# Edge attention of a four-layer graph network: who spreads head 1, who adds the sums, and the order of transposes and measures

## The edit

TensorE spreads head 1 ahead of step 1's transposes, and the products that spread a head take 128 rows (the other rows of the scores' tile are zero) where they took 8. The spread of head 0 for ScalarE stands ahead of a wait. `output` of a pair stands behind the next pair's second transpose, where it stood behind its first. Filler products on TensorE are added in steps 1, 2, 3 and 31, two ahead of the loop, and six taken away ahead of the transposes behind it. Four of five batches are normalised by VectorE into a buffer in SBUF and added to X by GpSimd. Statistics of tiles 0 to 2 are taken before the last two sums are added, and the norm is split at tile 3.

```diff
-        uvT = HT[0:40, 3900:3900 + N]
+        uv_all = HT[:, 3900:3900 + N]
+        uvT = uv_all[0:40]
+        normalised = [ROOT[:, b, :].rearrange("p (j c) -> p j c", c=32) for b in range(2)]
...
 # TensorE
-                    mm = pe.matmul(PF[0:TP, 1024 + c0:1024 + c1], ident[0:NX, 0:1].broadcast_to([NX, TP]), uvT[0:NX, c0:c1],
+                    mm = pe.matmul(PF[0:TP, 1024 + c0:1024 + c1], ident[:, 0:1].broadcast_to([128, TP]), uv_all[:, c0:c1],
...
+                def spread(h, at):
+                    for c0, c1 in ((0, 512), (512, N)):
+                        mm = pe.matmul(PF[0:TP, at + c0:at + c1], ident[:, h:h + 1].broadcast_to([128, TP]), uv_all[:, c0:c1],
+                                       start=True, stop=True)
+                    mm.then_inc(u_full, 1)
+                spread(0, 0)
                 emptied()
-                pe.wait_ge(act_free, n["a"])
-                for c0, c1 in ((0, 512), (512, N)):
-                    mm = pe.matmul(PF[0:TP, c0:c1], ident[0:NX, 0:1].broadcast_to([NX, TP]), uvT[0:NX, c0:c1],
-                                   start=True, stop=True)
-                mm.then_inc(u_full, 1)
-                stay_busy(4, 10)
+                stay_busy(4, 12)
+                idle_products = {1: 2, 2: 4, 3: 5, 31: 2}
                 def turn(i):
...
                         pe.wait_ge(gat_pt, i - 1)
+                    stay_busy(pt, idle_products.get(i, 0))
                     pe.wait_ge(gat_exp, i + 1)
...
                 for i in range(steps):
+                    if i == 1:
+                        pe.wait_ge(shift_ready, 2)
+                        spread(1, 1024)
                     turn(i)
-                    if i >= 2 and i % 2 == 0:
+                    if 3 <= i < steps - 1 and i % 2 == 1:
+                        output((i - 3) // 2)
+                    if i == steps - 2:
                         output(i // 2 - 1)
...
             def layer2_moe():
-                transposes(XN, busy=23)
+                transposes(XN, busy=17)
...
 # VectorE
-                        add_sums(i // 8 - 1, 0, 8).then_inc(gat_y, 1)
+                        b = i // 8 - 1
+                        if b >= 2:
+                            dve.wait_ge(gat_taken, b - 1)
+                        normalise(b, 0, 8, normalised[b % 2])[1].then_inc(gat_y, 1)
                 count_edges(steps - 1)
+                dve.wait_ge(gat_taken, 4)
                 dve.wait_ge(gat_turned, 5)
-                add_sums(4, 0, 6)
+                link(add_sums(4, 0, 6))
+                for t in range(3):
+                    ins = dve.bn_stats(stats[:, t, :], X[:, t, :])
+                link(ins)
+                variance(0, 3)
                 dve.wait_ge(gat_turned, 6)
                 ins = add_sums(4, 6, 8)
                 ins.then_inc(gat_taken, 1)
-                dve.wait_ge(gat_taken, 1)
+                dve.wait_ge(gat_taken, 5)
+                for t in range(3, NT):
+                    ins = dve.bn_stats(stats[:, t, :], X[:, t, :])
+                link(ins)
             def layer2_moe():
-                layer_norm(X, XN, True)
+                layer_norm(X, XN, True, measured=True, split=3)
...
 # ScalarE
-                    if i == 2:
-                        spread(1)
...
 # GpSimd
+            pool.memset(uv_all, 0.0)
...
                 pool.tensor_tensor(bent[:, i % 3, :], rising[:, i % 3, :], raw[h % 2][:, t, :], ALU.add).then_inc(bent_ready, 1)
+                if i in (18, 26, 34, NX * NT - 1):
+                    b = i // 8 - 2 if i < NX * NT - 1 else 3
+                    pool.wait_ge(gat_y, b + 1)
+                    for x, j, n_t in runs_of_tiles(b, 0, 8):
+                        ins = pool.tensor_tensor(x, x, normalised[b % 2][:, j:j + n_t], ALU.add)
+                    ins.then_inc(gat_taken, 1)
...
-            rstd()
+            rstd_parts(3)
```

More of the change, by code:

```diff
@@ L303, in build, with runs_of_tiles @@
         wn = col[:, 244:247]
+        normalised = [ROOT[:, b, :].rearrange("p (j c) -> p j c", c=32) for b in range(2)]
+        def runs_of_tiles(b, j0, j1):
+            x, j, runs = X[:, :, :].rearrange("p t (c h) -> p h t c", h=NX), j0, []
+            while j < j1:
+                h, t = divmod(8 * b + j, NT)
+                n_t = min(NT - t, j1 - j)
+                runs.append((x[:, h, t:t + n_t], j, n_t))
+                j += n_t
+            return runs
         no_edge = col[:, 240:241]
@@ L1419, in add_and_measure, with layer_norm @@
                 link(ins)
-            def layer_norm(src, dst, signal, measured=False, times=1.0, plus=1e-5):
+            def layer_norm(src, dst, signal, measured=False, times=1.0, plus=1e-5, split=NT - 1):
                 mv = col[:, 64:64 + NT * 2].rearrange("p (t s) -> p t s", t=NT)
                 if measured:
-                    variance(NT - 1, NT, times, plus)
+                    variance(split, NT, times, plus)
                 else:
@@ L1430, in layer_norm @@
                 for t in range(NT):
-                    if t == 0 or measured and t == NT - 1:
+                    if t == 0 or measured and t == split:
                         dve.wait_ge(rstd_ready, n["norm"] - (measured and t == 0))
@@ L2090, in count_edges, with normalise @@
                                       ALU.mult).then_inc(gat_pt, 1)
-                def add_sums(b, j0, j1):
+                def normalise(b, j0, j1, dst=None):
                     y = PS[0:TP, b % 2 if b < 4 else int(j0 == 0), :].rearrange("p (t c) -> p t c", c=64)
@@ L2097, in add_sums @@
                     link(dve.reciprocal(rden, den))
[L2098 to L2106, removed]
+                    if dst is None:
+                        dst = y[:, j0:j1, 0:32]
+                    return dst, dve.tensor_tensor(dst, y[:, j0:j1, 0:32], rden.unsqueeze(2).broadcast_to([TP, j1 - j0, 32]),
+                                                  ALU.mult)
+                def add_sums(b, j0, j1):
+                    y, ins = normalise(b, j0, j1)
+                    link(ins)
+                    for x, j, n_t in runs_of_tiles(b, j0, j1):
+                        ins = dve.tensor_tensor(x, x, y[:, j - j0:j - j0 + n_t], ALU.add)
                     return ins
@@ L2594, in spread @@
                     act.wait_ge(shift_ready, h + 1)
-                    if h in (1, 3):
-                        act.wait_ge(u_in[h // 2], 16)
+                    if h == 3:
+                        act.wait_ge(u_in[1], 16)
                     act.activation(PF[0:TP, 1024:1024 + N], u_wide[:, h - 1, :], ACT.Copy).then_inc(u_full, 1)
@@ L2748, in rstd, with rstd_parts @@
                 pool.tensor_tensor(col[:, 8 + t0:8 + t1], col[:, t0:t1], power[:, t0:t1], ALU.pow).then_inc(rstd_ready, 1)
-            def rstd_parts():
-                rstd(0, NT - 1)
-                rstd(NT - 1, NT)
+            def rstd_parts(split=NT - 1):
+                rstd(0, split)
+                rstd(split, NT)
             def bias_to_x(bias, normed):
@@ L2929, in experts @@
                                  ).then_inc(u_in[b], 16)
-                sp.wait_ge(gat_taken, 1)
+                sp.wait_ge(gat_taken, 5)
                 for e in range(2, NX):
```

## What the kernel has to compute

```python
def _L2_gnn_ref(x, W_u, b_u, W_v, src, dst):
    s_u = x @ W_u.T + b_u                      # 625 x 8
    s_v = x @ W_v.T
    e = s_u[src] + s_v[dst]
    e = jnp.where(e >= 0, e, 0.2 * e)
    m = jax.ops.segment_max(e, dst, num_segments=n_nodes)
    e_exp = jnp.exp(e - m[dst])
    denom = jax.ops.segment_sum(e_exp, dst, num_segments=n_nodes)
    probs = e_exp / denom[dst]
    xh = x.reshape(n_nodes, head_dim, num_heads)
    msg = xh[src] * probs[:, None, :]
    out = jax.ops.segment_sum(msg, dst, num_segments=n_nodes)
    return out.reshape(n_nodes, dim)

x = x + _L2_gnn_ref(_layernorm(x), W_u, b_u, W_v, src, dst)
x = x + _L2_ffn_ref(_layernorm(x)[None], ...)[0]
```

## Baseline

| | before |
|---|---|
| median of 3 runs | 929.78 us (929.6 to 930.07) |
| the profiled execution's own time | 929.73 us |
| its span | 927.9 us |
| PE busy in the span | 860.1 us, 93% |
| DVE busy | 436.2 us, 47% |
| ACT busy | 282.4 us, 30% |
| POOL busy | 178.7 us, 19% |
| PE's share of the chain that ended last | 75% |
| DVE's share of it | 14% |

### One profiled run, no edit

The page is one execution under the profiler, slowest core; times in us unless marked ns, Lnnn a source line. Parts: engine busy times, 40 slices in busy tenths (PEclk is TensorE's granted clock), DMA queues, the critical chain, the costliest instruction groups (busy, mean ns, idle before and its releaser), DMA issues.

```text
span 927.9 us, 15512 instructions
## 1 busy us (share of the span) xinstructions
PE 860.1 (93%) x5657; PEld 691.2 (74%) x5657; DVE 436.2 (47%) x1410; ACT 282.4 (30%) x629; POOL 178.7 (19%) x181
## 2 busy tenths in 40 slices
PE   6999998899999999899987779999999999999896
PEld 4786656799999877688966668787787755666765
DVE  7889655522222331642357986522436143440623
ACT  4221552222222114233336983333211112115210
POOL 3001000222221200035425873000100300000230
PEclk9999999999999999999997999999999999999999
DMA  8403002398995603249542000254200100312695
GB/s 296 166 2 96 1 1 56 103 332 318 325 329 213 237 1 137 56 137 314 181 152 96 1 2 1 76 196 147 91 1 1 35 0 1 137 43 94 223 382 214
DMA packets 28151, 120.49 MB, mean 130 GB/s; under 512 B 5539, under 2 KB 10175, under 8 KB 20275
## 3 DMA queue, kind: packets, MB, share of 16 engines
q1 hardware_dynamic: 22514, 104.47, 31.9%
q0 software_dynamic: 5280, 14.95, 4.6%
q10 hardware_dynamic: 285, 0.13, 0.1%
HBM read 106.18 MB, written 13.36 MB: 129 GB/s over the span
## 4 chain that ended last, share of the span: by engine, by line
PE 75%; DVE 14%; issue 4%; ACT 3%; DMA 2%; POOL 1%; DVEq 1%; SPq 0%; POOLq 0%; ACTq 0%
PE PS L856 8%; PE PS L489 6%; PE PS L871 5%; PE PS L923 4%; PE PS L501 4%; PE PS L575 4%; PE PS L907 4%; PE PS L663 3%; PE PS L1316 3%; PE PS L455 3%; PE PS L987 3%; PE PS L998 3%; PE PS L947 2%; PE PS L759 2%; PE PS L472 2%
## 5 line engine op out<-in xcount | busy, mean ns | idle before, releaser
L455 PE MATMUL PS<-const 128*128 128x128 f32 x678 | 88.1, 283 | 5.5 <-DVE X L1412 2.2
L455 PEld LDWEIGHTS PS<-const 128*128 128x128 f32 x678 | 82.1, 196 | 11.4 <-issue 4.1
L856 PE MATMUL PS<-HT,ring 128*128 128x128 f32 x680 | 79.1, 275 | 3.3 <-DVE HT L1575 1.7
L856 PEld LDWEIGHTS PS<-HT,ring 128*128 128x128 f32 x680 | 78.4, 192 | 4.6 <-issue 3.9
L2803 POOL DMA_INDIRECT slot_rows<-ST,route x41 | 41.4, 1010 | 148.9 <-ACT ST L2522 96.0
L2748 POOL TENSOR_TENSOR col<-col,power 125x4 f32<-125x4 f32 (+2 forms) x13 | 11.9, 919 | 292.2 <-DVE col L1405 212.5
L2841 POOL TENSOR_TENSOR arena<-arena,ring 125x625 f32<-125x625 f32 x40 | 55.7, 1419 | 28.0 <-ACT arena L2610 24.2
L1987 DVE TENSOR_TENSOR HT<-HT,PS 128x256 f32<-128x256 f32 (+1 forms) x51 | 19.1, 376 | 88.7 <-ACT HT L2511 70.5
L871 PE MATMUL PS<-ring,HT 128*128 128x256 f32 x204 | 46.8, 380 | 0.0
L1799 DVE TENSOR_SCALAR HT<-MB 125x628 bf16<-125x628 f16 x106 | 40.0, 377 | 10.0 <-PE PS L663 5.8
L663 PE MATMUL PS<-HT 125*128 125x126 bf16 x530 | 39.0, 230 | 3.5 <-DVE HT L1800 3.4
(11 more groups left out here) (482 smaller groups left out, 1668.4 us busy)
## 6 DMA issues: line engine op xcount, KB each, us to landing
ring<-in_experts SPq DMA_DIRECT2D x17, 1386.0 KB, 6.6
ring<-in_experts SPq DMA_DIRECT2D x17, 768.0 KB, 6.5
ring<-in_experts SPq DMA_DIRECT2D x11, 1026.0 KB, 7.5
arena<-in_experts SPq DMA_DIRECT2D x10, 1024.0 KB, 10.6
ring<-in_experts SPq DMA_DIRECT2D x7, 1024.0 KB, 8.8
arena<-in_experts SPq DMA_DIRECT2D x6, 1026.0 KB, 8.4
arena<-in_gnn SPq DMA_DIRECT2D x5, 1024.0 KB, 5.7
ring<-in_experts SPq DMA_DIRECT2D x8, 513.0 KB, 3.7
```

The costliest lines, as they stand in the source:

```text
L455: pe.matmul(PS[:, bank, at:at + 128], ident, ident, start=True, stop=True)
L856: mm = pe.matmul(PS[:, bank, at:at + SLOTS], both[:, j, k, m * 128:(m + 1) * 128], xs[0][i % 2][:, k, :], start=(k == 0), stop=(k == KD - 1))
```

## A guess before measuring

VectorE was taken to bound most of the edge attention, with TensorE and VectorE alternating in the last steps. Terms: 2.5 + 2.8 + 1.5 - 0.8 + 1.2 = 7.2 us gained, giving 922.6 us, range 919.5 to 926.8.

## On the chip

New time over old: 0.9953, so close to no change.

The changed kernel takes 924.05 us (median of 11 runs, 921.85 to 928.77), the kernel before 929.13 us beside it (median of 11 runs, 925.65 to 930.67). The ratio is 0.9953, with a 95% interval of 0.9937 to 0.9969: 4.4 us less, between 2.9 and 5.9.

A forecast was written before the change was run, and what follows sets the result against it.

The forecast's parts named there:

- two terms: The forecast's 2.5 us for the opening and 1.5 us for the order of the outputs in the loop.
- the adds: Loop: adds to X leave VectorE, 0.75 us for each of four batches, 2.8 us gained; GpSimd may give back 0.8.
- the tail: End of the stage: three of five measures and the first power move into the last sum's wait; 1.2 us gained.
- the order of the outputs: Loop: with outputs behind both transposes of a pair, waits of 1.87 and 1.40 us partly go; 1.5 us gained.
- the opening: Start of edge attention: TensorE spreads head 1, head 0 without its wait; VectorE's head 1 masks start earlier; 2.5 us gained.
- The full-height operand: Opening: 128-row spread products should hold the clock, a spread taking about 1.2 us where head 0 took 2.43.

## Afterwards

### Why the prediction was right on the whole, and where it was not

The forecast was 922.6 us, 0.7% less, with a range of 919.5 to 926.8; measured were 924.05 us and 0.47% less (0.31 to 0.63%). The direction and the range hold, and the sum was too large: 7.2 us against 4.4 by the ratio of the runs, and 6.1 by the length of the stage in the two profiles. The stage here is the time from the copy of the turned tiles ahead of the attention to the first expert's products, in one profiled execution of each kernel. That the sum came as near as it did is in part luck: two terms, 4.0 us together, gave next to nothing, and the adds and the tail gave 2.5 us more than they were given.

**The main cause of the gain** is that VectorE, which paces the loop, no longer adds the sums to X. With those adds alone put back, the kernel took 926.73 us, a ratio of 0.9990 (0.9975 to 1.0004) to the kernel before, and the stage 98.98 us instead of 95.06: 3.9 of the 6.1 us. The changed kernel's own ratio, 0.9953 (0.9937 to 0.9969), has no overlap with that, so the runs show it too. The forecast had 2.8 for VectorE's time, less 0.8 for GpSimd's adds in the way of its others, so 2.0. The 2.8 was right (the four adds take 0.69, 0.74, 0.68 and 0.73 us); the 0.8 was mis-sized. The other 1.1 us goes with a fall of the granted clock at the longer pause: with the adds on VectorE TensorE waited 1.79 us at the second batch and the clock was 0.57 in the 4 us behind, and in the kernel before 1.87 us and 0.64; with the adds on GpSimd, in the changed kernel and in five variants of it, the clock stayed at 1.00 there (the changed kernel's wait was 1.01 us). The forecast had put these waits and dips down to the order of the outputs. GpSimd's adds took 1.0 to 1.15 us a batch, and no net cost of that is seen: from the spread of head 5 to that of head 6, between which the first of them lies, both kernels took 8.36 us. GpSimd stood idle for 21.5 us ahead of its other adds, where it had 28.0 before. The Trainium skill, page "GPSIMD Engine Reference", section "4.1 Engine selection", sends elementwise adds to VectorE and calls GpSimd about 2 times slower for two inputs; here the ratio is 1.15 to 0.75 us for the same batch (VectorE reading one operand from PSUM, GpSimd both from SBUF), about 1.5, and the slower engine was still the right one, because it was not the one that the loop waited for.

**The step that failed is the opening.** A head's source scores must be spread over all partitions before VectorE can mask them; the forecast gave TensorE's spread of head 1, in place of ScalarE's later one, and that of head 0 without its wait, 2.5 us. The lead was there, 2.59 us at head 2, and it was gone two heads later: ScalarE's spread of head 3 needs a transfer of heads 3 to 7 that takes 19.76 us from 488.52 us on (19.5 to 19.8 us in the four profiles that wait for it). Before, ScalarE came to it at 509.33 us, just behind the transfer's end (near 508.0 us, an estimate: its issue then and the time it takes in the changed kernel); now it came early, waited 3.18 us, TensorE stood for 3.70 us, and the clock fell to 0.79 and 0.78 in the two 4 us windows behind. With head 3 in a transfer of its own the kernel took 921.12 us, ratio 0.9929 (0.9906 to 0.9952), and the stage 92.11 us, 2.95 less. With head 1 spread by ScalarE again, and the transfer left whole, the kernel took 922.70 us, ratio 0.9945 (0.9928 to 0.9962), and the stage 94.32 us, 0.74 less than with TensorE's spread. With head 3 in its own transfer the stage is 93.85 us with ScalarE's spread of head 1 and 92.11 with TensorE's, so that the spread is then worth 1.74 us. So that part of the change gave nothing here, and the reason was a transfer's end that the waits of the kernel before did not show, since another wait ended about 1 us later.

The DMA share stands at 0.29 to 0.33 from 492 to 504 us, while the transfer runs, as if five engines of sixteen carried it (5/16 is 0.31). The Trainium skill, page "DMA: Bandwidth & Descriptors", section "Why a DMA increments its semaphore by 16 and not by 1", says that the number of engines is the largest up to 16 that divides the slowest dimension on both sides; for 125 partitions that is 5, and the share in the trace agrees with it. Loads of 120 and 5 partitions, as this kernel has them elsewhere, were not tried here.

**The full-height operand** was to hold the clock: the products that spread a head take 128 rows where they took 8. The clock did hold, for another reason. With 8 rows again, and all else as changed, the kernel took 923.18 us (ratio 0.9932, 0.9909 to 0.9955), the granted clock was 1.0 up to 496 us and the spread of head 0 took 1.32 us. Before, it fell to 0.53 in the same place, with a gap of 0.63 us ahead of the spread of head 0 that the change takes away. Which of the gap, the two more fillers and the earlier start does it was not isolated.

**The order of the outputs**, the summing products of a pair of steps behind both transposes of the next pair instead of behind the first, had 1.5 us. With the old order alone put back, the kernel took 923.48 us (ratio 0.9927, 0.9902 to 0.9953) and the stage 95.05 us against 95.06: the new order gained nothing. VectorE's counts waited 9.2 us instead of 7.2 for transposes, as forecast, and its masks 5.8 instead of 7.8, so the time was only moved to another wait. The clock also fell further in that profile (0.50 from 512 to 516 us, against 0.78), so that a small loss by the new order is not ruled out.

**The tail**, three of the layer norm's five measures and the first power taken while the last sum is turned, had 1.2 us and gave 1.75, from the last turned sum to the first expert (11.11 to 9.36 us, and 9.36 or 9.37 in every variant that keeps it). The forecast was right in what moves and undersized it: the norm of the first tiles does not wait for the second power at all.

The adds, TensorE's spread of head 1 and the order, each taken out by itself, and the tail as read from the profiles sum to 3.92 - 0.74 + 0.0 + 1.75 = 4.9 us of the stage's 6.1. The rest, about 1.2 us, lies in what no run took out: the earlier spread of head 0, the fillers, the clock in the opening, and a second fall of the clock in the kernel before (0.57 from 556 to 560 us, behind the third batch) that no variant has. That the ratio of the runs gives 4.4 us (2.9 to 5.9) where the stage gives 6.1 is in part the choice of the execution: the profiled one of the changed kernel was 1.5 us under its median. The time outside the stage differs by up to 4.5 us between profiled executions, so a single pair of them cannot settle the rest.

### What to carry to other kernels

Moving work to a slower engine pays when the slower one has slack and the faster one sets the pace: price it by the pacing engine's time, and then look at what its shorter pauses do to the clock of TensorE. Before a lead is counted as won, list the transfers that the stage still needs and when each ends: one that ends 1 us ahead of its user today is the next bound, and a trace of the kernel before does not name it as a wait. When runs scatter by more than the effect, cut out the stage by two fixed instructions and compare its length, and look at where the clock fell in each profile before believing a difference of a microsecond.

### What the runs showed of the hardware

- Pauses of TensorE of about 1.8 to 3.7 us went with a fall of the granted clock in some places (1.79 us: 0.57 behind it; 3.70 us: 0.79 and 0.78), and not in others (1.87 us ahead of head 3 with its own transfer: 1.00 behind it, in both profiles that have it). With the wait of 3.18 us for a transfer away, the spread of head 4 came 2.95 us earlier: 1.8 us of it at the wait, and 1.1 us behind it where the clock had been at 0.78. The Trainium skill, page "TensorE: Matmul & The Clock Gate", section "Part 1: The HAM clock gate (the "warmup" mystery)", says that activity releases the throttle and idleness sets it, and that the moment varies from run to run; these rows agree with the first (the clock is back at 1.00 from 516 us on, with TensorE at work again), and for the second they show only that like pauses ended differently in different kernels.
- A product over 8 rows at full clock takes what one over 128 rows takes: 1.32 against 1.33 us for the same 625 columns.
- A transfer to 125 partitions kept a DMA share of about 0.3 and took 19.76 us. It and the one issued just ahead of it bring 2,136 KB (2.19 million bytes), about 110 GB/s over that time.
